# Experts phase: order of copies, loads and biases at the chunk boundaries, and a pitch of 258 for the dispatched rows

**Trace summary.** How to read it: one execution, slowest core, us unless ns; L and a number is a source line. 1 busy time by engine, 2 the same in 40 slices (tenths; PEclk the granted TensorE clock), 3 DMA queues, 4 the chain that set the end, 5 groups by cost and what they waited for, 6 DMA issues and landing times. The chain is left out here.

```text
span 2123.9 us, 43999 instructions
## 1 busy us (share of the span) xinstructions
PE 1981.5 (93%) x16950; PEld 1462.9 (69%) x16950; DVE 1438.7 (68%) x2833; ACT 1042.4 (49%) x1875; POOL 437.2 (21%) x282
## 2 busy tenths in 40 slices
PE   7999999999999879899996999999878988889898
PEld 6777777777777634344444888888767777677685
DVE  5977877777878835454554888898754655646645
ACT  4444444444444434345443555555432844826637
POOL 0100001100001014345444555545200000000000
PEclk9999999999999989999999999999989999999999
DMA  6133433333432258788876877777367576584663
GB/s 175 65 109 110 138 115 105 119 105 114 133 121 102 100 185 220 224 222 241 231 213 183 249 247 242 245 232 244 127 221 244 160 241 207 168 298 145 199 236 120
DMA packets 228051, 380.02 MB, mean 179 GB/s; under 512 B 23647, under 2 KB 90117, under 8 KB 227717
## 3 DMA queue, kind: packets, MB, share of 16 engines
q1 hardware_dynamic: 218629, 360.42, 53.8%
q10 hardware_dynamic: 9216, 16.78, 2.1%
HBM read 251.00 MB, written 126.12 MB: 178 GB/s over the span
## 5 line engine op out<-in xcount | busy, mean ns | idle before, releaser
L90 PE MATMUL p_pu<-p_xT_high,p_win_high 128*128 128x512 f32 (+1 forms) x816 | 330.9, 405 | 14.2 <-DVE p_win_low L85 11.9
L446 ACT ACTIVATE p_t<-p_pu,p_tbias,p_taps 128x512 f32<-128x512 f32 (+1 forms) x192 | 146.7, 764 | 357.9 <-PE p_pu L92 357.0
L91 PE MATMUL p_pu<-p_xT_high,p_win_low 128*128 128x512 f32 (+1 forms) x816 | 314.1, 385 | 0.0
L92 PE MATMUL p_pu<-p_xT_low,p_win_high 128*128 128x512 f32 (+1 forms) x816 | 313.9, 385 | 0.0
L1472 DVE COPY e_taken<-e_pun 128x1024 f32<-128x1024 f32 x126 | 154.2, 1224 | 129.4 <-PE e_pun L1399 88.6
L1472 ACT COPY e_taken<-e_pun 128x1024 f32<-128x1024 f32 x122 | 123.4, 1013 | 223.1 <-PE e_pun L1399 184.1
L563 DVE SCALAR_TENSOR_TENSOR p_t<-p_pu,p_taps,p_t 128x256 f32<-128x256 f32 (+1 forms) x384 | 208.4, 543 | 6.9
L847 POOL TENSOR_TENSOR q_y<-q_y 128x512 f32<-128x512 f32 x128 | 160.3, 1271 | 195.6 <-DVE q_y L868 195.6
L85 POOL TENSOR_TENSOR p_xT_low<-p_xT,p_xT_high 128x2048 fp32r<-128x2048 f32 (+1 forms) x16 | 71.3, 4455 | 619.8 <-ACT p_xT_high L80 619.8
L90 PEld LDWEIGHTS p_pu<-p_xT_high,p_win_high 128*128 128x128 f32 x816 | 156.3, 192 | 46.7 <-DVE p_xT_low L85 10.0
L92 PEld LDWEIGHTS p_pu<-p_xT_low,p_win_high 128*128 128x128 f32 x816 | 155.7, 191 | 32.9
(11 more groups left out here) (163 smaller groups left out, 3882.9 us busy)
## 6 DMA issues: line engine op xcount, KB each, us to landing
q_av<-s_SV SPq DMA_DIRECT2D x64, 512.0 KB, 4.2
s_Z<-q_z SPq DMA_DIRECT2D x128, 256.0 KB, 3.2
o_zin<-s_Z SPq DMA_DIRECT2D x64, 512.0 KB, 3.9
e_ff<-in_L_ffn_f SPq DMA_DIRECT2D x64, 512.0 KB, 4.7
e_it<-in_L_ffn_f SPq DMA_DIRECT2D x48, 512.0 KB, 5.1
s_X<-p_t SPq DMA_DIRECT2D x64, 256.0 KB, 2.3
s_SV<-k_shared SPq DMA_DIRECT2D x64, 256.0 KB, 2.0
s_SV<-p_sout SPq DMA_DIRECT2D x64, 256.0 KB, 2.0
```

Source lines behind the costliest of these rows:

```text
L90: pe.matmul(out, a[0], b[0], start=start, stop=False)
L91: pe.matmul(out, a[1], b[0], start=False, stop=False)
L92: return pe.matmul(out, a[0], b[1], start=False, stop=stop)
L446: nc.scalar.activation(t[r][m % 2][:, c], pu[(W + n) % 3][:, c], ACT.Identity, bias=tbias[:, w:w + 1], scale=taps[:, w, 2:3]).then_inc(t_o ...
```

**Old kernel.**

| what | before |
|---|---|
| median of three runs | 2126.2 us (2124.18 to 2128.08) |
| profiled execution, its time | 2126.09 us |
| profiled execution, its span | 2123.9 us |
| TensorE matmul busy (PE) | 1981.5 us, 93% |
| VectorE busy (DVE) | 1438.7 us, 68% |
| ScalarE busy (ACT) | 1042.4 us, 49% |
| mean granted TensorE clock | 0.983 |

**Task.**

```python
grouped = x.reshape(B, g, t, d)                       # 256 groups of t = 32 tokens, d = 512
logits = jnp.einsum('bgtd,des->bgtes', grouped, controller) + tie
perm = (logits == jnp.max(logits, axis=-3, keepdims=True)).astype(x.dtype)
dispatched = jnp.einsum('bgtd,bgtes->bgesd', grouped, perm)        # 32 x 4 = 128 slots a group
inner = relu(jnp.einsum('bgesd,desf->bgesf', dispatched, f1) + bias)   # f = 32
intermediate = jnp.einsum('bgesf,esfd->bgesd', inner, f2)
out = jnp.einsum('bgesd,bgtes->bgtd', intermediate, perm)
x = layernorm(x + out)
```

**Change tried.** In the program of each engine:

- SyncE: the loads of the next chunk's first x tiles and of the residual tiles (in the last chunk: five residual tiles) go from quad 16 to quad 24; the first weights of the next chunk follow them in the queue at quad 24, where before they came one by one at quads 24 to 27 after those loads.
- ScalarE: at the last tile of a chunk (m = 16) its "send" copy comes ahead of `root` and `finish` of the tile before.
- VectorE: at a chunk boundary the "send" copy comes ahead of `moments` and `scale`, which go behind it; `clear` stays where it was. The biases are made ready (`prepare`) after the third send of the first chunk and not after its last.
- The rows of a pair of groups in `taken` lie at a pitch of 258 elements (1,032 bytes), where they lay at 256 (1,024 bytes).

```diff
-        taken = sb("taken", [P, DT * GC * ES])
-        rows = taken[:].rearrange("p (k b e g) -> p k b e g", k=DT, b=GP, e=ES)
+        taken = sb("taken", [P, DT * GP * (2 * ES + 2)])
+        rows = taken[:].rearrange("p (k b x) -> p k b x", k=DT, b=GP)[:, :, :, 0:2 * ES].rearrange("p k b (e g) -> p k b e g", e=ES)
...
-                    if i + NF < Q or i + NF < Q + NO and c + 1 < CHUNKS:
+                    if i + NF < Q:
                         load_weights(n + NF)
-                    if i == Q // 2:
+                    if i == Q - NF:
                         if c + 1 < CHUNKS:
                             for m in range(NX):
                                 load_x(c + 1, m)
...
                         else:
                             for m in range(NR + NX):
                                 load_res(LATE + m)
+                    if Q <= i + NF < Q + NO and c + 1 < CHUNKS:
+                        load_weights(n + NF)
...
+                    if c < CHUNKS and m == TC:
+                        take("send", c, 2 * m - 1)
                     if c and m >= behind:
                         root(j)
...
                     if c and m >= behind:
                         finish(j)
-                    if c < CHUNKS and m:
+                    if c < CHUNKS and 0 < m < TC:
                         take("send", c, 2 * m - 1)
...
-                    if c and m >= behind:
+                    if c and m >= behind and (m < TC or c == CHUNKS):
                         scale(j)
                     if c < CHUNKS and m:
                         take("send", c, 2 * m - 2)
+                        if c and m == TC:
+                            moments(j)
+                            scale(j)
+                        if c == 0 and m == PT - 1:
+                            prepare()
                         if m % PT == 1 and m < 3 * PT:
                             take("pick", c, m // PT + 1)
                     if c and behind - 1 <= m < TC + behind - 1:
                         add(j + 1)
                         if c < CHUNKS and m == TC - 1:
                             clear(c)
-                        moments(j + 1)
+                        else:
+                            moments(j + 1)
                 if c == CHUNKS:
                     break
                 if c == 0:
-                    prepare()
                     clear(0)
```

**After the run.** The kernel needs nearly the same time, 0.35% less.

| | before | changed |
|---|---|---|
| median, 11 runs each | 2126.62 us (2121.38 to 2131.28) | 2118.28 us (2112.35 to 2123.06) |
| ratio | 1 | 0.9965, 95% interval 0.9953 to 0.9976 |
| profiled execution, its time (span) | 2126.09 us (2123.9) | 2118.62 us (2116.5) |
| mean granted TensorE clock | 0.983 | 0.980 |

The changed kernel is 0.35% faster: 7.4 us by the ratio (5.1 to 10.0 by its interval), 8.3 by the medians. The forecast was 2113.5 us, 12.7 less than before. In 12 more runs, beside others of the kernel before, the same changed kernel had a ratio of 0.9962 (0.9951 to 0.9974).

What follows compares the result with a forecast made beforehand. The prediction took TensorE to bound the phase. It summed boundaries 7.8, biases 1.2, late fetch 3 and pitch 0.5 to 12.5 us saved, and predicted 2113.5 us, range 2105 to 2119.

Steps and rivals of the forecast that it cites:

- The boundaries: At three chunk boundaries, layer 1 starts at 1716.1 instead of 1718.7 us: 2.6 us each, 7.8 us in three.
- The early biases: First chunk: biases take about 2 us between last copy and memset; put early, 1.2 us of it counted as gained.
- The late fetch: Foreign tiles leave the middle of the weight stream; of 4.1 us that weights' loads hold TensorE, 3 us counted.
- The pitch: Layer 1's reads, about 1.3 us a pair of quads, 64 pairs; no row shows them held up, 0.5 us counted.
- the opposite case: Layer 1's reads at 1,024 bytes cost something now, so the pitch gains up to 10 us more; no separate chance given.
- The feared loss: Layer 1's reads at 1,032 bytes take a third longer: 0.43 us a pair, 28 us in all, ending about 2141 us.

**Why the direction was right and the size too large.**

**The main cause.** The change makes the kernel 7.4 us faster (ratio 0.9965) because the last copies of a chunk no longer stand behind the statistics and the normalisation of a tile of the chunk before. TensorE's wait before layer 1 falls from 3.8, 4.1 and 3.8 us at the three boundaries to 1.3 or 1.4 us, and the dispatch stages from 79.4 to 76.8 us each, 8.1 us in three. With this order alone the kernel was 7.2 us faster (ratio 0.9966, 0.9949 to 0.9982). Of the other parts nothing is seen beyond it: order, biases and late fetch together gave 8.5 us (0.9960), and with the pitch 7.4, both within their intervals.

**The boundaries, 7.8 us expected: right in size, with a wrong step.** I took the dispatch matmuls that end at 1712.35 us for the last of the chunk. They are the last but one; the timeline of the kernel before has another 32 behind them:

```profile
1713.74 1.17 PE L1372 MATMUL e_pun<-e_picked,e_xt 32*128 32x128 f32 x32 [0.40 <-DVE e_taken L1472]
```

The idle time was thus 3.8 us and not 6.4, and the copy of ScalarE could run from 1714.9, not from 1712.4. That the saving came out right is luck of two times: I let VectorE's last copy (1.23 us) follow the memset, which ends at 1714.87 us, and in fact it waits for the dispatch matmuls, which end at 1714.91. Behind either it ends the wait; 1.4 us remain.

**The early biases, 1.2 us expected: perhaps half of it.** From the first dispatch matmuls on a tile of x that TensorE had to wait for to the first layer 1 the first dispatch took 32.4 us before and 30.8 in the changed kernel. Over all traces it took 31.3 to 32.6 us in the five with late biases and 30.8 to 31.9 in the ten with early ones; the means are 0.6 us apart. No run has the early biases alone.

**The late fetch, 3 us expected: its waits went, the time is not settled.** The 4.1 us that layer 1 waited for weights are gone with this part alone, and the kernel took 2.1 us less (ratio 0.9990, 0.9977 to 1.0003), which fits 3 as well as nothing. Its quad stages took 250.5 us against 250.7: 3.5 us less idle, but 8.0 us more at half clock. I counted a removed wait as time without asking what else the stage would wait for.

**The pitch, 0.5 us expected, with up to 10 us more as the opposite case: the mechanism is real, the time is not there.** Layer 1 of a pair of quads takes 1.14 us at 258 and 1.32 at 256, 11.5 us over 64 pairs. With the pitch alone the kernel was 3.6 us faster (0.9983); in three other pairs of kernels that differ in the pitch alone the ratios put 258 at 1.1 us slower (0.9960 at 256, 0.9965 at 258), 3.0 us faster and 1.7 us faster. The mean, about 2 us, is an estimate from these four. In the changed kernel, at 258, TensorE stood idle for 28.8 us in the quad stages; with 256 in its place 22.6, and with 257, where layer 1 took about 1.42 us, 17.6: in these single traces part of what TensorE saves, it stands idle. The feared loss, a third more for layer 1, did not come at 258.

**What the stages wait for.** TensorE's code is fetched in packets of 16 KB over the same 16 DMA engines as the weights, and all 21 idle stretches over 0.3 us in the changed kernel end 1.1 to 1.75 us after such a packet. With half of the weights' bytes the idle time fell from 28.8 to 8.3 us and the four stages from 251.6 to 223.0 us; with an eighth, the last three stages had no idle stretch over 0.2 us and took 52 us each, 8 to 12 us less than in the full kernel. The kernel that was taken to be bound by TensorE (93% busy) is in these stages also held up by how fast its code comes in beside the weights. Beside the idle time, the clock is part of the price: at the lower level (0.5 of full, 1.2 GHz) layer 2 of a pair of quads took 3.6 to 3.7 us and not 1.99. The quad stages of the changed kernel show 27.3 us at that level, with half of the weights 10.2. In the changed kernel's trace each of the three stretches at half clock inside a stage (from 1630.5, 1907.0 and 2050.4 us) comes within 4 us of the start of an idle stretch of 1.9 to 2.5 us; those from 1862.3, 1997.6 and 2035.3 us, 2.0 to 2.4 long, had none behind them. The kernel before shows 15.0 us at the lower level, but its trace has a clock of 0.983, and no other of 87 executions of that kernel has more (median 0.980), so how much of the difference the change made is open.

**The step that failed** is therefore the sum: late fetch, biases and pitch were put down as 4.7 us on top of the boundaries. The boundaries' share is firm, 8.1 us in the traces before and after and 7.6 with the new order alone; the whole gained 7.4 (5.1 to 10.0), so the rest came to -0.7 us (-3.0 to 1.9) in place of 4.7. The phase was read as bound by TensorE throughout, from its busy share, so that each wait or read saved was time saved. In the traces before and after layer 1 took 11.1 us less and its 4.1 us of waits for weights were gone, while idle time that no releaser explains ("issue") rose from 19.1 to 28.9 us over the groups of both layers and layer 2 took 6.4 us more, at the lower clock: together nothing gained. Measured one by one, order, pitch and late fetch gave 7.2, 3.6 and 2.1 us, 12.9 together, near the forecast; their intervals are too wide to say which of them lost most of its worth in the company of the others. The "issue" times behind layer 1 (9.7 us in one of its groups alone, more than twice the weights' 4.1) were in the profile before and were passed over.

**Open.** With half of the weights layer 1 was busy only 7.7 us less at 258 than at 256, where its pairs at full clock promise 11.5, and 1.9 us of time were measured; why not more is open. Whether late code or late weights would limit the stage, were one of them cured alone, was not settled: the run that should have added code added almost none, and each cut of the weights relieved both. How the load delays the code is not shown: a packet itself takes about 1 us whether the weights are whole or an eighth. Why a pitch of 1,032 bytes is read faster than 1,024 is shown as a fact and not explained.

**What to carry to other kernels.**

A wait at a stage's boundary on a copy that stands behind unrelated work in its engine's program could be counted in full here: nothing else was due in that time. A saving inside a stage where the DMA engines were 88% busy could not: cut the bytes in a trial run first, and see whether the stage gets shorter. Idle time put down to "issue" in a long unrolled stretch should be laid beside the packets of the instruction queue; if it ends just after them, as here, faster instructions may only lengthen it. And before a stage's length is compared between two traces, take a second trace of one kernel: here the stages' sum moved by 4 us between two of the same kernel (251.6 and 255.7).

**What the runs showed of the hardware.**

- TensorE stood idle for its own code up to 3.4 us at a time, in stages where the DMA engines were 88% busy; a packet of code took about 1 us in its transfer in the traces looked at, loaded or not, and in the changed kernel the matmuls resumed 1.1 to 1.75 us after it. With the weights cut to an eighth the same code came in time in the last three stages.
- Reading the moving operand in pieces of 8 bytes, layer 1 of two quads took 1.32 us at a step of 1,024 bytes, 1.14 at 1,032 and about 1.42 at 1,028. At half clock the gain is gone: the first four quads of the second chunk, run almost wholly at half clock, took 3.62 us at 1,024 and 3.61 at 1,032. ScalarE's copies that write pieces of 32 bytes at these steps took 1.012, 1.044 and 1.118 us; VectorE's stayed at 1.225 us at the first two and took 1.227 at the third.
